# Half precision projections with folded biases, and expert weight pieces split on ScalarE and VectorE

**Trace summary.** One profiled execution on the slowest core, in us unless ns is written; L12 is line 12 of the kernel. 1 busy time (PEld: TensorE's weight loads), 2 busy tenths in 40 slices (PEclk: granted clock), 3 DMA queues, 4 the chain that ended last, 5 costly groups with the idle time before them and its releaser, 6 DMA issues. The chain is left out here.

```text
span 1622.7 us, 49403 instructions
## 1 busy us (share of the span) xinstructions
PE 1463.8 (90%) x16310; PEld 1264.6 (78%) x16311; DVE 1047.3 (65%) x2196; ACT 1005.1 (62%) x1768; POOL 811.2 (50%) x893
## 2 busy tenths in 40 slices
PE   4889899888898989859889999999999999999996
PEld 3677777767777777748778888888888898888886
DVE  2777776878877777859845555555555555555554
ACT  3787776878877777706545555555555555555553
POOL 4455555555555555307734554454544544544544
PEclk8899988999988898959989999999999999999999
DMA  3343333444433333520175322322322322323222
GB/s 127 99 119 109 105 100 101 125 115 127 122 101 112 108 115 109 135 80 0 42 263 145 52 48 44 50 46 45 52 45 45 52 45 45 50 45 47 48 45 43
DMA packets 94392, 134.12 MB, mean 83 GB/s; under 512 B 10898, under 2 KB 72468, under 8 KB 93268
## 3 DMA queue, kind: packets, MB, share of 16 engines
q1 hardware_dynamic: 66836, 94.83, 19.4%
q0 software_dynamic: 27456, 37.77, 14.3%
HBM read 73.58 MB, written 52.69 MB: 78 GB/s over the span
## 5 line engine op out<-in xcount | busy, mean ns | idle before, releaser
L1293 PE MATMUL pe_h<-xe_T,we_sb 128*128 128x256 f16 x3408 | 421.0, 274 | 12.3 <-issue 9.8
L1307 PE MATMUL pe_y<-we_sb,h_hl 128*128 x3408 | 418.3, 273 | 0.6 <-DVE h_hl L1361 0.6
L1358 DVE TENSOR_TENSOR sq_sb<-r_sb 128x512 f32<-128x512 f32 x284 | 196.1, 690 | 320.5 <-ACT r_sb L1253 311.5
L1293 PEld LDWEIGHTS pe_h<-xe_T,we_sb 128*128 x3408 | 332.9, 98 | 57.1 <-issue 17.8
L1307 PEld LDWEIGHTS pe_y<-we_sb,h_hl 128*128 128x128 f16 x3408 | 332.6, 98 | 39.6 <-issue 1.2
L1201 POOL DMA_INDIRECT rows_in<-xn_rows,idx_st x146 | 147.7, 1012 | 371.4 <-PE pe_x L1274 307.1
L1253 ACT ACTIVATE r_sb<-pe_h 128x512 f32<-128x512 f32 x284 | 167.6, 590 | 163.8 <-PE pe_h L1293 163.8
L1211 POOL DMA_INDIRECT out_rows<-y_sb,idx_st x142 | 244.7, 1723 | 46.3 <-issue 43.1
L1361 DVE TENSOR_TENSOR h_hl<-sq_sb,h_hl 128x512 f16<-128x512 f32 x284 | 196.6, 692 | 21.4
L1257 ACT ACTIVATE h_hl<-r_sb 128x512 f16<-128x512 f32 x284 | 178.9, 630 | 19.7
L1243 ACT ACTIVATE y_sb<-pe_y,p_st 128x256 f32<-128x256 f32 x142 | 67.2, 473 | 176.2 <-PE pe_y L1307 163.3
(11 more groups left out here) (150 smaller groups left out, 2499.9 us busy)
## 6 DMA issues: line engine op xcount, KB each, us to landing
wp_raw<-in_w SPq DMA_DIRECT2D x64, 256.0 KB, 4.2
w_split<-wp_s SPq DMA_DIRECT2D x64, 256.0 KB, 3.0
we_sb<-w_split SPq DMA_DIRECT2D x8, 2048.0 KB, 8.6
xg<-in_x SPq DMA_DIRECT2D x18, 512.0 KB, 6.1
cg<-in_ctxT SPq DMA_DIRECT2D x18, 512.0 KB, 6.7
out_rows<-x SPq DMA_DIRECT2D x64, 128.0 KB, 3.3
xn_rows<-xn SPq DMA_DIRECT2D x64, 128.0 KB, 1.8
vw<-vw SPq DMA_DIRECT2D x32, 192.0 KB, 2.5
```

What stands on the lines that cost most here:

```text
L1293: i = pe.matmul(ps_h[:, c % 2, half * MT:(half + 1) * MT], weights(v, w, ci * F + f * P, P), xT[:, b, a, ci], start=(ci == 0 and w == 0 an ...
L1307: i = pe.matmul(ps_y[:, b, s, 0:D], h_hl[:, c % HR, a, half * MT + s * P:half * MT + (s + 1) * P], weights(v, w, at, D), start=(c == 0 and ...
L1358: dve.tensor_tensor(sq_sb[:, c % 2], r_sb[:, c % 2], r_sb[:, c % 2], ALU.mult).then_inc(sq_done, 1)
```

**Timings so far.**

- time, median of 3 runs: 1624.12 us (1622.22 to 1653.01)
- the profiled execution's own time: 1624.59 us
- its span: 1622.7 us
- PE busy: 1463.8 us (90%)
- DVE busy: 1047.3 us (65%)
- ACT busy: 1005.1 us (62%)
- POOL busy: 811.2 us (50%)

**Reference program.**

```python
def attention(query, kv, Wq, bq, Wk, bk, Wv, bv, Wo, bo):      # H, HD, W = 16, 16, 16
    Q, K, V = (split_heads(a @ w.T + b) for a, w, b in ((query, Wq, bq), (kv, Wk, bk), (kv, Wv, bv)))
    Kp = jnp.pad(K, ((0, 0), (0, 0), (W - 1, 0), (0, 0)))
    Vp = jnp.pad(V, ((0, 0), (0, 0), (W - 1, 0), (0, 0)))
    Kw, Vw = Kp[:, :, idx], Vp[:, :, idx]                       # the last 16 keys of each token
    scores = jnp.einsum('bhsd,bhswd->bhsw', Q, Kw) / np.sqrt(HD)
    attn = jax.nn.softmax(jnp.where(mask, scores, -jnp.inf), axis=-1)
    out = jnp.einsum('bhsw,bhswd->bhsd', attn, Vw)
    return out.transpose(0, 2, 1, 3).reshape(b, s, d) @ Wo.T + bo

x = x + tanh(g_xattn) * attention(layernorm(x), ctx, ...)
x = x + tanh(g_ffn) * moe(layernorm(x))    # top 2 of 8 experts, hidden width 1024, squared relu
```

**Modification.**

- The three projections' operands (`w_hl`, `c_hl`, `xT_hl`) are f16 instead of f32r, with the weights scaled by 16. The softmax's scale and the gate before the residual take the factor out again.
- The bias of Q stays and is scaled by 16. K is kept without its bias and its zero padding becomes the negative bias. V is kept without its bias, its padding becomes the negative bias, and the bias times Wo is added once to `gbo`. The matmul that added V's bias (four in a group) is gone.
- The low half of q is made on VectorE out of PSUM, and not on GpSimd from a copy that ScalarE made; all four head copies of q are made on VectorE, two were on ScalarE.
- The low half of an expert weight piece is made on VectorE, one round later, with the scale inside; ScalarE does one rounding with the scale instead of a scaling and a rounding; GpSimd does nothing for it.

```diff
-        w_hl = sa("w_hl", [P, 3, 2, DC, D], F32R)
+        w_hl = sa("w_hl", [P, 3, 2, DC, D], F16)
-        c_hl = sa("c_hl", [P, 2, DC, GT], F32R)
+        c_hl = sa("c_hl", [P, 2, DC, GT], F16)
-        xT_hl = sa("xT_hl", [P, 2, DC, GT], F32R)
+        xT_hl = sa("xT_hl", [P, 2, DC, GT], F16)
...
@@ GpSimd
-                if part == 1:
-                    pool.tensor_tensor(q_hl[:, 1], full[:, :, :], q_hl[:, 0], ALU.subtract).then_inc(q_lo, 1)
...
-            def low_piece(k, r):
-
-                b = r % 2
-                pool.wait_ge(wp_hi, cnt(k, r))
-                if not isint(k) or r >= 2:
-                    pool.wait_ge(wp_out[b], 16 * (4 * k + r // 2))
-                pool.tensor_tensor(wp_s[:, b, 1], wp_raw[:, b], wp_s[:, b, 0], ALU.subtract).then_inc(wp_done, 1)
...
@@ ScalarE
-                    keep_full(k, r, 1)
...
-                    for c in range(DC):
-                        i = act.activation(kT[:, g, 0, c, :, KPAD:KS], ps_g[:, c].rearrange("p (b s) -> p b s", b=GB),
-                                           ACT.Identity, bias=bqk[:, 1, c:c + 1])
-                    i.then_inc(k_hi, 1)
+                    act.activation(kT[:, g, 0, :, :, KPAD:KS], ps_g[:, :, :].rearrange("p c (b s) -> p c b s", b=GB), ACT.Copy).then_inc(k_hi, 1)
...
-                act.activation(wp_raw[:, b], wp_raw[:, b], ACT.Copy, scale=WS).then_inc(wp_step, 1)
                 if not isint(k) or r >= 2:
                     act.wait_ge(wp_out[b], 16 * (4 * k + r // 2))
-                act.wait_ge(wp_step, cnt(k, r))
-                act.activation(wp_s[:, b, 0], wp_raw[:, b], ACT.Copy).then_inc(wp_hi, 1)
+                act.activation(wp_s[:, b, 0], wp_raw[:, b], ACT.Copy, scale=WS).then_inc(wp_hi, 1)
...
-                if r % 4 == 2 and has_next(k, r):
-                    heads_of_q(k, r + 4, (0,))
...
-                    if r % 4 == 2:
-                        heads_of_q(k, r + 4, (1,))
...
@@ TensorE
-                        pe.matmul(dst, one_r[:, :], bv_hl[:, :], start=True, stop=False)
                         for ci in range(DC):
                             for a, w in ((0, 0), (0, 1), (1, 0)):
                                 i = pe.matmul(dst, c_hl[:, a, ci, b * P:(b + 1) * P], w_hl[:, 2, w, ci],
-                                              start=False, stop=(n == 3 * DC - 1))
+                                              start=(n == 0), stop=(n == 3 * DC - 1))
...
@@ VectorE
+            def low_q(k, r):
+
+                dve.wait_ge(q_hi, gcnt(k, r))
+                for c in range(DC):
+                    i = dve.scalar_tensor_tensor(out=q_hl[:, 1, c], in0=ps_g[:, c], scalar=bq_s[:, c:c + 1], in1=q_hl[:, 0, c],
+                                                 op0=ALU.add, op1=ALU.subtract)
+                i.then_inc(q_lo, 1)
...
+            def low_piece(k, r):
+                b = r % 2
+                dve.wait_ge(wp_hi, cnt(k, r))
+                dve.scalar_tensor_tensor(out=wp_s[:, b, 1], in0=wp_raw[:, b], scalar=WS, in1=wp_s[:, b, 0],
+                                         op0=ALU.mult, op1=ALU.subtract).then_inc(wp_done, 1)
...
                 if r % 4 == 2 and has_next(k, r):
-                    last_heads_of_q(k, r + 4)
+                    heads_of_q(k, r + 4, (0, 1))
                 if valid(k, r, 0):
                     take_o(k, r)
                 if r % 4 == 1 and ahead(k, r):
                     aggregate_in(k, r + 7)
+                if r % 4 == 1 and has_next(k, r):
+                    low_q(k, r + 4)
                 if r % 4 == 2 and has_next(k, r):
                     low_k(k, r + 4)
+                    heads_of_q(k, r + 4, (2, 3))
...
+                if valid(k, r, 1):
+                    low_piece(k, r - 1)
```

More of the change, by code:

```diff
@@ L52 @@
 WS = 64.0
+WA = 16.0
 NEG = -1.0e30
@@ L75, in gcnt, with build_kernel @@
     return k * (2 * per) + (r // 4 + 1) * per
-def build_kernel(nc, x, ctxT, gx, gf, wqT, bq, wkT, bk, wvT, bv, woP, bo, wgT, w1, w2, consts, out):
+def build_kernel(nc, x, ctxT, gx, gf, wqT, bq, wkT, bk, wvT, bv, bvP, woP, bo, wgT, w1, w2, consts, out):
     ctx = ExitStack()
@@ L121, in build_kernel @@
         bqk = sa("bqk", [P, 2, DC])
-        bv_raw = sa("bv_raw", [33, D])
-        bv_hl = sa("bv_hl", [33, D], F32R)
-        one_r = sa("one_r", [33, P], F32R)
+        bq_s, bk_n = sa("bq_s", [P, DC]), sa("bk_n", [P, DC])
+        bv_n = sa("bv_n", [QB, D])
+        bv_p = sa("bv_p", [P, 2])
+        bv_rep = sa("bv_rep", [P, 2, P])
         gbo = sa("gbo", [P, D])
+        gx_s = sa("gx_s", [P, 1])
         xg = sa("xg", [P, 2, GB, D])
         cg = sa("cg", [P, 2, DC, GT])
-        c_hl = sa("c_hl", [P, 2, DC, GT], F32R)
+        c_hl = sa("c_hl", [P, 2, DC, GT], F16)
         xn = sa("xn", [P, GB, D])
-        xT_hl = sa("xT_hl", [P, 2, DC, GT], F32R)
+        xT_hl = sa("xT_hl", [P, 2, DC, GT], F16)
         stat = sa("stat", [P, GB, 6])
@@ L168, in build_kernel @@
         const_in, weights_in, bias_in = sem("const_in"), sem("weights_in"), sem("bias_in")
-        bv_in, wo_in = sem("bv_in"), sem("wo_in")
+        wo_in = sem("wo_in")
         init_dve, init_pool, init_act = sem("init_dve"), sem("init_pool"), sem("init_act")
@@ L176, in build_kernel @@
         q_ps, q_hi, q_lo, qd_done = sem("q_ps"), sem("q_hi"), sem("q_lo"), sem("qd_done")
+        pads, bias_ps, bias_sum = sem("pads"), sem("bias_ps"), sem("bias_sum")
         k_ps, k_hi, k_lo = sem("k_ps"), sem("k_hi"), sem("k_lo")
@@ L180, in build_kernel @@
         s_ps, mx_done, s_sub, e_done = sem("s_ps"), sem("mx_done"), sem("s_sub"), sem("e_done")
-        sum_done, bv_zero, qd3_done = sem("sum_done"), sem("bv_zero"), sem("qd3_done")
+        sum_done = sem("sum_done")
         pT_ps, pT_hi, pT_lo, rinv_done = sem("pT_ps"), sem("pT_hi"), sem("pT_lo"), sem("rinv_done")
@@ L248, in _ @@
             sp.dma_start(cst[:, :], consts).then_inc(const_in, 16)
-            sp.dma_start(bv_raw[0:1, :], bv.rearrange("(a n) -> a n", a=1)).then_inc(bv_in, 16)
-            sp.dma_start(bv_raw[32:33, :], bv.rearrange("(a n) -> a n", a=1)).then_inc(bv_in, 16)
             for n, w in enumerate((wqT, wkT, wvT)):
@@ L255, in _ @@
             sp.dma_start(bqk[:, 1, :], bk).then_inc(bias_in, 16)
+            sp.dma_start(bv_n[:, :], bv.rearrange("(a n) -> a n", a=1).broadcast_to([QB, D])).then_inc(bias_in, 16)
+            sp.dma_start(bv_p[:, :], bvP).then_inc(bias_in, 16)
             sp.dma_start(gates[:, 0:1], gx.rearrange("(a n) -> a n", a=1).broadcast_to([P, 1])).then_inc(bias_in, 16)
@@ L334, in split_c @@
                 pool.wait_ge(c_hi, gcnt(k, r))
-                pool.tensor_tensor(c_hl[:, 1], cg[:, g], c_hl[:, 0].bitcast(F32), ALU.subtract).then_inc(c_lo, 1)
+                pool.tensor_tensor(c_hl[:, 1], cg[:, g], c_hl[:, 0], ALU.subtract).then_inc(c_lo, 1)
             def add_xb(k, r):
@@ L345, in low_part @@
                 g = (r // 4) % 2
-                pool.wait_ge(full_done, gcnt(k, r, 3) - 2 + (0, 1, None, 2)[part])
+                pool.wait_ge(full_done, gcnt(k, r, 2) - (1 if part == 0 else 0))
                 if part == 0:
-                    pool.tensor_tensor(xT_hl[:, 1], full[:, :, :], xT_hl[:, 0].bitcast(F32), ALU.subtract).then_inc(xT_lo, 1)
-                if part == 1:
-                    pool.tensor_tensor(q_hl[:, 1], full[:, :, :], q_hl[:, 0], ALU.subtract).then_inc(q_lo, 1)
+                    pool.tensor_tensor(xT_hl[:, 1], full[:, :, :], xT_hl[:, 0], ALU.subtract).then_inc(xT_lo, 1)
                 if part == 3:
@@ L378, in _ @@
             split_c(0, 0)
-            low_part(0, 0, 1)
-            pool.wait_ge(init_act, 4)
+            low_part(0, 0, 3)
+            pool.wait_ge(init_act, 2)
+            pool.tensor_scalar(gx_s[:, :], gtanh[:, 0:1], 1.0 / WA, None, ALU.mult)
+            pool.wait_ge(bias_sum, 1)
             pool.tensor_scalar(gbo[:, :], gbo[:, :], gtanh[:, 0:1], None, ALU.mult).then_inc(init_pool, 1)
@@ L383, in _ @@
             add_xb(0, 0)
-            low_part(0, 0, 3)
             def step(k, r):
@@ L405, in step @@
                         add_xb(k, r + 4)
-                if r % 4 != 2 and has_next(k, r):
+                if r % 4 in (0, 3) and has_next(k, r):
                     low_part(k, r + 4, r % 4)
@@ L409, in step @@
                     rstd_in(k, r + 7)
-                if valid(k, r, 0):
-                    low_piece(k, r)
             schedule(pool, step)
@@ L428, in keep_full @@
                 if part > 0:
-                    act.wait_ge(xT_lo if part == 1 else q_lo, gcnt(k, r))
+                    act.wait_ge(xT_lo, gcnt(k, r))
                 elif not isint(k) or r >= 4:
                     act.wait_ge(v_lo, gcnt(k, r - 4))
-                if part != 1:
-                    i = act.activation(full[:, :, :], ps_g[:, :, :], ACT.Copy)
-                else:
-                    for c in range(DC):
-                        i = act.activation(full[:, c], ps_g[:, c], ACT.Identity, bias=bqk[:, 0, c:c + 1])
```

(90 more changed lines are left out.)

**Forecast.** In the attention stage the limit was to pass from TensorE to VectorE, 37.3 us a group plus about 1 us of waits. With 19 us gained over 16 groups and 2 us longer start: 1624 - 19 + 2 = 1607 us, range 1578 to 1640.

**Outcome.** The kernel now needs 1.8% more time.

The changed kernel takes 1652.8 us (median of 10 runs, 1650.89 to 1658.59). The kernel before, in the same comparison, takes 1627.55 us; the ratio is 1.0177, 95% interval 1.0136 to 1.0217. It is slower, by about 25 us.

What follows compares the result with a forecast made beforehand.

Steps and rivals of the forecast that it cites:

- What leaves TensorE: Attention stage: four bias matmuls and 24 cheaper f16 matmuls of V save 2.2 us a group, TensorE falling 35.0 to 32.8.
- The freed time of ScalarE and GpSimd: Attention stage: both engines lose far more work than TensorE, but neither sets the pace, so it counts as nothing.
- What comes to VectorE: Attention stage, per group: four low pieces, two low halves of q, two head copies, 8 x 0.75 = 6.0 us; VectorE 31.3 to 37.3.
- About 1 us of waits: Attention stage: VectorE and TensorE hand batches to each other, adding about 1 us to VectorE's 37.3, so 38.3 us a group.
- The group of 39.5 us: Attention stage before the change: one of 16 groups of four batches lasts 440.05 - 400.59 = 39.5 us.
- The way to the slower side: Attention stage: 4 of VectorE's extra 6 us exposed, 2.2 saved, group 41.3 us, kernel about 1655; slower by over 2%, chance 0.14.
- The gain that was forecast: Attention stage: 1.2 us saved in each of 16 groups, 19 us in all, before some 2 us of longer start.

**Why the prediction was wrong.**

The prediction said 1607 us, a small gain; measured were 1652.8 us, slower by 1.8%, outside its range of 1578 to 1640.

**The main cause.** The low half of the expert weight piece, put on VectorE and one round later, cost 54 us: with that part alone taken back to GpSimd and ScalarE the changed kernel took 1598.95 us, and with that part alone put into the kernel before it took 1675.25 us, against 1624.67. It acts in two ways that runs show. First, the DMA queue waits for the piece before it issues the next group's two loads of 512 KB. They then start 3.8 to 6.3 us ahead of the turn of TensorE's loop and not 10.7 to 15.0, and TensorE's stop at the turn grows from 2.6 to 5.2 us: moving only those loads ahead brought the stop to 2.3 us and the kernel from 1652.8 to 1633.72 us. That the loads hold up a fetch of TensorE's instructions is the likely reason, but not shown. Second, the piece's subtraction stands still while GpSimd subtracts: it takes 0.675 us alone and 1.28 on average. With GpSimd's two colliding subtractions shortened as well, the kernel took 1615.04 us. Some 20 of the 54 us go with a lower granted clock (about 0.943 against 0.962), by an estimate from the runs of the kernel before, in which 0.001 of clock went with about 1.1 us; the lower clock may itself follow from the stops. The clock doesn't explain the loss against the kernel before: at 0.945 both, the changed kernel took 1650.89 to 1652.15 us and the kernel before 1624.67 and 1628.49.

One whole group is the fairest measure of the forecast's terms. The stretches from one turn of the loop to another, eight groups long, before, after, and after with the piece back on GpSimd (length, then busy time of TensorE, its weight loads, VectorE, ScalarE and GpSimd, then the granted clock):

```profile
257.07:580.67 323.60, 285.83 (x4320) 235.23 (x4321) 253.35 (x544) 255.82 (x424) 178.44 (x232) 0.95 0.40 115
```

```profile
260.42:609.87 349.45, 276.24 (x4288) 209.93 (x4289) 309.80 (x600) 199.19 (x352) 116.96 (x189) 0.92 0.37 106
```

```profile
242.66:556.52 313.86, 260.08 (x4288) 200.74 (x4289) 275.02 (x569) 216.69 (x385) 153.69 (x225) 0.97 0.42 119
```

A group took 323.60/8 = 40.5 us before and 349.45/8 = 43.7 after; the forecast had 39.5 and 38.3.

**What leaves TensorE (2.2 us a group, for four bias matmuls and 24 f32 matmuls of V; nothing for Q and K): right at full clock, and a little more.** The V projection of a group took 4.9 us before and takes 2.79 us after, Q's twelve matmuls went from 3.04 to 2.75 us and K's from 3.07 to 2.76. But TensorE's busy time in a group fell only from 285.83/8 = 35.7 to 34.5 us, at a granted clock of 0.92 against 0.95; with the piece back on GpSimd it was 32.5 us, at 0.97.

**The freed time of ScalarE and GpSimd, counted as nothing.** No run separates what it is worth. What was left out is GpSimd's remaining work: its subtractions of 2.13 us each are what VectorE's piece stands still behind.

**What comes to VectorE (6.0 us a group): the term that was mis-sized.** Four pieces and two low halves of q were all priced at 0.75 us, from a row whose first input lies in PSUM. The low half of q does cost 0.747 us. The pieces, with two inputs in SBUF, cost 4 x 1.279 = 5.1 us and not 3.0. In all, VectorE's busy time in a group went from 253.35/8 = 31.67 to 309.80/8 = 38.73 us, 7.1 more and not 6.0, against a forecast of 37.3 in all.

**"About 1 us of waits" between VectorE and TensorE: the step that failed most.** VectorE stands idle for 43.7 - 38.7 = 5.0 us a group. The sum left the DMA queue out. It was held by the piece (202.9 us of waits for VectorE in 400 us), and TensorE's idle time at a turn doubled from 2.6 to 5.2 us; VectorE then waits for TensorE. At six turns this is 15 us, and moving the loads gave back 19. The figure of 1 us was too small even without the piece: with it back on GpSimd a group took 313.86/8 = 39.2 us and VectorE was busy for 275.02/8 = 34.4 of them, which leaves nearly 5. In no kernel here does VectorE stand idle for less than 3.0 us a group.

**The group of 39.5 us** was one group, not the mean: over all rounds the kernel before needs 4 x 10.09 = 40.4 us.

**The way to the slower side** had the size (1655 us) from a group of 41.3 us, 4 of the added 6 us exposed between one batch's output and the next one's low probabilities. That is where the stretched piece sits: in the timeline it made VectorE 1.6 us late for the low probabilities. But its other half, the loads at the turn, was not in it, so that the size agrees is in part luck. The gain that was forecast did exist in size: without the piece on VectorE the same change is 1.3% faster than the kernel before (0.9797 to 0.9936), though most of that goes with a higher granted clock.

**What to carry to other kernels.**

Before work is moved to an engine with time to spare, look at where its inputs lie and at what runs beside it: price an SBUF to SBUF subtraction by such a row, and lay GpSimd's instructions over the place where it will stand: alone the piece took 0.675 us, less than its price, and beside GpSimd up to 2.5. Then ask who waits for the moved result, and whether it now comes a round later. A DMA queue that waits for it holds back every transfer behind that wait, so issue the large loads ahead of it, and see in a loop where they land against the turn.

**What was not expected of the hardware.**

- A VectorE instruction with two SBUF inputs that begins after a GpSimd subtraction is fully stopped by it: 8 columns took 0.15 us alone and 1.43 and 1.51 us in two collisions, and ended 0.03 us after it. The f16 head copies, with one tensor input, were stretched too, from 750 to 1303 ns on average, in the kernel where they lay beside GpSimd's addition of 2.36 us.
- A loop's turn cost TensorE at least 2.1 us in every kernel here, and up to 6.3 us where 1 MB of loads was under way. At the turn that was looked at closely, an instruction packet moved only after the data queue had dropped from 97% of the engines. In the 8 us ahead of its turns the changed kernel moves one instruction packet at each, and a second in the stop itself; with the loads issued early both are moved ahead, at all six turns.
- The longer stop often goes with a lower clock. Busy time by stretch, right after a turn, in the kernel after and then in the kernel before:

```profile
435.39:439.00 3.61, 3.61 (x32) 3.12 (x33) 1.54 (x3) 1.95 (x4) 0.58 (x3) 0.56 0.77 179
```

```profile
415.11:418.00 2.89, 2.89 (x63) 2.69 (x63) 1.45 (x3) 2.19 (x6) 2.21 (x5) 1.00 0.54 158
```

After 3.88 us of idle time the granted clock is 0.56, near the lower level of 1.2 GHz, and the eight transposes take 1.94 us; after 2.70 us it is 1.00 (2.4 GHz), and they take 1.06. In the changed kernel they took 1.94 us at all six turns, before at two, and 1.83 at a third. The length of the stop doesn't decide it alone: in the kernel before, 1.94 us followed stops of 2.42 and 2.52 us, and with its loads issued late 1.06 us followed stops of 3.33 and 3.48.
